# Expert layers that route, place and scatter each sample in turn, with the shared expert as a dense stage

## The chip, the cores and the metric

One NeuronCore of a Trainium2 chip runs the whole program in one launch. The metric is the device time of one execution in microseconds (us), the median of several runs. All values are float32 unless said.

## The reference

A stream h of 8 samples of 333 tokens (256 image, 77 text), each token 256 wide, passes nine layers. After the first, each is `h = h + layer(layernorm(h))`. They are, in order: a token mixer (tok), an attention with relative bias of 16 heads (a0), **an expert layer (f0)**, a banded attention (a1), an int8 product (f1), a local attention (a2), **a second expert layer (f2)**, a rotary attention (a3) and a low-rank feed-forward (f3).

Both expert layers have 8 experts, and each token takes its best 2:

```python
# f0: width 1024, biased, relu
logits = x @ Wr + br;  w = softmax(logits);  keep the top 2, divide by their sum
out = sum_e w[e] * (relu(x @ W1[e] + b1[e]) @ W2[e] + b2[e])
# f2: width 704, gated, no biases, and a shared expert for every token
out = mlp(x, base) + sum_e w[e] * mlp(x, exp[e])
mlp(x) = (silu(x @ w_gate) * (x @ w_up)) @ w_down        # w_gate, w_up side by side: 1408 columns
```

The reference computes all experts for all tokens; the kernel computes only the chosen ones.

## The kernel before

The layers are stages, one after the other, with a barrier of all engines between them. The stream h stays in SBUF, one tile of 128 tokens per column block, three tiles a sample (the third holds 77 tokens). Each engine has its own program in a stage, and semaphores order them. There is no planner; the order of the Python code of an engine is its order of work.

An expert layer (`stage_moe`, L2023) is three stages.

`stage_route` (L1371) loops over the samples. VectorE takes the norm's statistics (`dve_stats`), GpSimd the reciprocal root (`pool_rstd`, L162), VectorE applies it (`dve_apply`, L169), TensorE transposes the tile (L1366), ScalarE copies it out (L1357), TensorE computes 8 logits for each token (L1441, L1444). SyncE stores each normalised sample in DRAM (L1417) and loads the weights of one expert after each (L1572), behind one DMA that zeroes the expert rows in DRAM (L1554). After the loop, VectorE ranks the experts of all 24 tiles at once: 14 steps, five of them of 1536 elements per partition (L1493 to L1498). Each of these small steps waits on a semaphore for the one before it (`ordered`).

`stage_dispatch` (L1625) loads tables, counts with two matmuls how many tokens before each one chose its expert, and works out with some 35 ordered steps the row of each (token, choice) pair, in a list where the experts follow each other in whole blocks of 128. Then GpSimd scatters the samples by indirect DMA, six to a sample (L1612). In f0 it does so inside this stage. In f2 it does so in the next stage, beside the blocks of the shared expert.

`stage_blocks` (L1759) runs blocks of 128 rows: 49 in f0; in f2 it is 24 blocks of the shared expert (as a ninth expert over all padded tokens) and then 49. A block loads x (L1920, on SyncE's queue), transposes it (L1809), multiplies it with the weights of its expert (L1827: x is the stationary side and 352 or 512 columns of weights move), applies bias or gate (L1885, L1867, L1881), transposes the hidden tile (L1816), copies (L1862), multiplies down (L1840) and stores y (L1852, on ScalarE's queue). TensorE's order interleaves the first half of block i with the second half of block i-1.

The next attention stage gathers two rows per token by indirect DMA, and adds them to h with their gates (`Combine`, L1992, L2015), and in f2 also the row of the shared expert (L1999, L2012).

## Time and profile before

| | us |
|---|---|
| median of 3 runs | 3718.57 (3716.44 to 3725.09) |
| the profiled execution, its own time | 3721.49 |
| the span of its profile | 3719.6 |
| TensorE busy | 3104.0 (83% of the span) |
| VectorE / ScalarE / GpSimd busy | 1648.6 / 1294.2 / 348.5 |
| mean granted TensorE clock | 0.883 of full speed |
| bytes moved by DMA | 148.43 MB, mean 40 GB/s |

TensorE is the busiest engine over the whole span, but shares are averages over stages with different limits: the expert layers have long stretches in which it has little to do. The view of the engines' busy time by stretch shows them. In the float32 matmul rows of the trace one `matmul` of the code is two records, so a block of f2 with eight up-products has 16 records of L1827.

### The profile page before, as it was taken

The numbers are of one execution on the slowest core, as the hardware profiler recorded it, in microseconds if no ns is written. First come the engines' busy times: TensorE is split into PE (matmuls) and PEld (weight loads), VectorE is DVE, ScalarE is ACT, GpSimd is POOL, SyncE is SP. The second block draws the span as 40 slices with busy tenths as digits, with TensorE's granted clock in tenths as the row PEclk, the third lists the DMA queues.
The fourth block names the chain that finished last, engine by engine and source line by source line (L and its number), as shares of the span: only waits on it lengthen the run. The fifth ranks groups of instructions, "written<-read, shape, count | busy, mean of one in ns | idle before, by whom it ended". The sixth has DMA issues, their size and how long they took to land. (4 is left out here: it accounts for less than half of the span.)

```text
span 3719.6 us, 49955 instructions
## 1 busy us (share of the span) xinstructions
PE 3104.0 (83%) x15434; PEld 1894.7 (51%) x15435; DVE 1648.6 (44%) x4887; ACT 1294.2 (35%) x3328; POOL 348.5 (9%) x393
## 2 busy tenths in 40 slices
PE   5879999999860799968888275699999969999799
PEld 3545555555450567645556144466666634444344
DVE  3545566555522122227777744311111136666521
ACT  0134444444400111117777031122222226555511
POOL 0000000000004000022100011320000032120000
PEclk8689999999955899989999596799999978888766
DMA  7000000000082211110000006420100020000000
GB/s 136 11 1 1 1 1 1 1 1 1 1 281 92 87 34 32 32 56 23 13 5 1 4 13 239 143 73 31 31 30 31 31 64 24 12 20 1 8 15 15
DMA packets 105706, 148.43 MB, mean 40 GB/s; under 512 B 12776, under 2 KB 89467, under 8 KB 104795
## 3 DMA queue, kind: packets, MB, share of 16 engines
q1 hardware_dynamic: 74987, 96.44, 8.0%
q10 hardware_dynamic: 20464, 25.15, 2.7%
q0 software_dynamic: 10112, 24.99, 2.2%
q8 instruction: 82, 1.34, 0.2%
q14 instruction: 61, 0.50, 0.0%
HBM read 97.03 MB, written 49.50 MB: 39 GB/s over the span
## 5 line engine op out<-in xcount | busy, mean ns | idle before, releaser
L1827 PE MATMUL psum_banks<-f_w_up,f2b_x_t 128*128 x1168 | 360.2, 462 | 0.7 <-ACT f2b_x_t L1847 0.7
L790 ACT ACTIVATE a_s<-a_s,a_neg_max 128x333 f32<-128x333 f32 x384 | 216.8, 565 | 339.2 <-DVE a_neg_max L827 339.2
L2659 ACT ACTIVATE a_e<-psum_banks 128x999 f32<-128x999 f32 x256 | 252.2, 1003 | 138.9 <-PE psum_banks L2589 136.2
L1827 PEld LDWEIGHTS psum_banks<-f_w_up,f2b_x_t 128*128 128x128 f32 x1168 | 217.5, 191 | 110.6 <-issue 3.3
L1881 DVE TENSOR_TENSOR f2b_hid<-psum_banks,f2b_silu 128x352 f32<-128x352 f32 x146 | 76.6, 525 | 335.5 <-PE psum_banks L1827 335.5
L1840 PE MATMUL psum_banks<-f_w_down,f2b_hid_t 128*128 (+1 forms) x876 | 215.5, 388 | 1.2 <-ACT f2b_hid_t L1862 1.2
L827 DVE CUSTOM_DVE_ANT_0 a_s<-psum_banks,a_bias 128x333 f32<-128x333 f32 x384 | 177.9, 501 | 66.3 <-PE psum_banks L706 66.1
L1205 ACT ACTIVATE a_s<-a_s,a_neg_max 128x205 f32<-128x205 f32 (+2 forms) x384 | 192.9, 508 | 23.9 <-DVE a_neg_max L1244 23.9
L2703 DVE TENSOR_REDUCE a_den<-a_e 128x4 f32<-128x1332 f32 x96 | 147.0, 1536 | 109.4 <-ACT a_e L2659 109.4
L1840 PE MATMUL psum_banks<-f_w_down,f0b_hid_t 128*128 x784 | 179.1, 382 | 2.1 <-ACT f0b_hid_t L1862 2.1
L1827 PE MATMUL psum_banks<-f_w_up,f0b_x_t 128*128 x392 | 179.2, 600 | 0.7 <-ACT f0b_x_t L1847 0.7
L1840 PEld LDWEIGHTS psum_banks<-f_w_down,f2b_hid_t 128*128 128x128 f32 (+1 forms) x876 | 154.6, 189 | 41.0 <-issue 25.7
L717 PEld LDWEIGHTS psum_banks<-ident,a_s 128*128 128x128 f32 (+1 forms) x1152 | 135.7, 143 | 76.1 <-ACT a_p_t L782 29.2
L717 PE MATMUL psum_banks<-ident,a_s 128*128 128x128 f32 (+1 forms) x1152 | 160.1, 275 | 17.0 <-ACT a_p_t L782 15.5
L2589 PE MATMUL psum_banks<-a_q_rot_masked,a_k_rot 32*128 32x333 f32 x768 | 169.4, 528 | 3.3 <-DVE a_q_rot_masked L2697 1.7
L2589 PE MATMUL psum_banks<-a_k_t,a_q_plain_masked 32*128 32x333 f32 x768 | 170.1, 523 | 1.2 <-ACT a_e L2659 1.1
L1244 DVE CUSTOM_DVE_ANT_0 a_s<-psum_banks,a_band 128x205 f32<-128x205 f32 (+2 forms) x384 | 145.1, 428 | 55.4 <-PE psum_banks L1097 55.4
L706 PE MATMUL psum_banks<-a_k_t,a_q_t 64*128 64x333 f32 x768 | 160.8, 495 | 1.0 <-DVE a_k_t L848 1.0
L1885 DVE TENSOR_TENSOR f0b_hid<-psum_banks,f0b_b_up 128x512 f32<-128x512 f32 x98 | 67.6, 691 | 206.4 <-PE psum_banks L1827 117.5
L1840 PEld LDWEIGHTS psum_banks<-f_w_down,f0b_hid_t 128*128 128x128 f32 x784 | 146.4, 192 | 21.0 <-issue 2.8
L1862 ACT ACTIVATE f2b_hid_t<-psum_banks 128x512 f32<-128x512 f32 (+2 forms) x219 | 66.8, 378 | 258.7 <-PE psum_banks L1816 258.7
L1117 PE MATMUL psum_banks<-ident,a_s 128*128 128x128 f32 (+1 forms) x896 | 130.1, 280 | 30.8 <-DVE a_p_t L1261 17.0
(372 smaller groups left out, 5230.0 us busy)
## 6 DMA issues: line engine op xcount, KB each, us to landing
f_w_up<-f_wgu_dram SPq DMA_DIRECT2D x9, 1408.0 KB
x_rows_dram<-f_zeros SPq DMA_DIRECT2D x2, 6272.0 KB, 19.6
f2b_x<-x_rows_dram SPq DMA_DIRECT2D x73, 128.0 KB, 2.0
y_rows_dram<-f2b_y ACTq DMA_DIRECT2D x73, 128.0 KB, 1.7
f_w_up<-f_w_dram SPq DMA_DIRECT2D x8, 1024.0 KB
f_w_down<-f_w_dram SPq DMA_DIRECT2D x8, 1024.0 KB
f0b_x<-x_rows_dram SPq DMA_DIRECT2D x49, 128.0 KB, 2.0
y_rows_dram<-f0b_y ACTq DMA_DIRECT2D x49, 128.0 KB, 1.7
```

The lines of the kernel that those rows point to most:

```text
L706: last = nc.tensor.matmul(psum[:, S_BANK + 2 * (f % 2) + x, 0:SEQ], q_t[rows, c, t * P:(t + 1) * P], k_t[rows, c, :], start=True, stop=True)
L717: last = nc.tensor.transpose(psum[0:ROWS[kt], T_BANK + t_bank.slot((g, x, kt)), t * P:(t + 1) * P], s[:, g % 2, x, t, kt * P:kt * P + ROWS ...
L790: last = nc.scalar.activation(part, part, ACT.Exp, bias=neg_max[:, g % 2, t, x:x + 1], scale=-1.0, accum_out=row_sum[:, g % 2, t, x:x + 1])
L827: last = nc.vector.tensor_tensor_reduce(out=s[:, g % 2, x, t, :], in0=psum[:, S_BANK + 2 * (f % 2) + x, 0:SEQ], in1=w.bias[:, 2 * c + x, o ...
L1117: last = nc.tensor.transpose(psum[0:ROWS[kt], b, at * P:(at + 1) * P], s[:, g % 3, strip, t, kt * P:kt * P + ROWS[kt]], ident[:, :])
L1205: nc.scalar.activation(part, part, ACT.Exp, bias=neg_max[:, g % 3, t, strip:strip + 1], scale=-1.0, accum_out=row_sum[:, t, at:at + 1]).th ...
L1244: nc.vector.tensor_tensor_reduce(out=s[:, g % 3, strip, t, lo:hi], in0=psum[:, S_BANK + strip, COLUMN[t]:COLUMN[t] + hi - lo], in1=band[:, ...
L1827: last = nc.tensor.matmul(psum[:, u, 0:HALF], x_t[:, k, :], plan.w_up[:, bass.ds(e, 1), k, u * HALF:(u + 1) * HALF].rearrange("p a f -> p ...
L1840: last = nc.tensor.matmul(psum[:, Y_BANK, 0:D], hid_t[0:CW[c], c, :], plan.w_down[0:CW[c], bass.ds(e, 1), c, :].rearrange("p a d -> p (a d)"),
L2589: last = nc.tensor.matmul(psum[:, BANKS * (f % 2) + x - first, 0:SEQ], own, other, start=True, stop=True)
L2659: nc.scalar.activation(e[:, g % 2, first:first + BANKS, :], psum[:, b:b + BANKS, 0:SEQ], ACT.Exp, scale=SCALE).then_inc(scores_drained, 1)
L2703: nc.vector.tensor_reduce(den[:, t, quad * STRIPS:(quad + 1) * STRIPS], e[:, g % 2, first:first + STRIPS, :], AX.X, ALU.add).then_inc(summ ...
```

## The change

Regions. Each expert now owns a fixed region of 21 blocks (`Plan.REGION`, enough if all tokens chose it) in the two DRAM buffers, 21504 rows each instead of 9344. The row of a pair is the start of its expert's region plus the number of earlier tokens that chose it, which needs no totals. So `stage_sort` replaces `stage_route` and `stage_dispatch`: a loop over the samples, written out in the instruction streams, in which each sample is normalised, routed (`dve_logits`, `dve_choose`), counted (`pe_counts`), placed (`dve_place`) and scattered from SBUF, with no store of x to DRAM. A running count `free` carries from sample to sample. After the last sample, 15 steps on one partition (`dve_list`) write which expert and which row each block has.

Clearing. The two buffers are zeroed once, in `stage_relative` (a0), by two DMAs on SyncE's queue, for both expert layers.

Shared expert. In f2 it leaves the blocks (49 are left) and becomes part of `stage_sort`: the weights are stationary, the 333 tokens of a sample move, so that the hidden tile comes out transposed. Its result is added to h there, and the next stage adds two rows a token instead of three. The weights of the eighth routed expert are loaded in the block stage (`late=1`), as their SBUF space holds the hidden tile.

Blocks. x is loaded from ScalarE's queue, two blocks ahead; the row of a block is read from the list; TensorE waits for the weights of each block's expert (`sets_ready`) instead of for all; the biases of f0 are loaded expert by expert.

The core of the diff:

```diff
@@ stage_relative
+            @block.sync
+            def _(sp):
+                sp.wait_ge(w.bias_loaded, 16 * P // w.COPIES)
+                for dram in (x_rows, y_rows):
+                    sp.dma_start(dram.rearrange("(b p) d -> p b d", p=P),
+                                 h[:, NS, 0, :].unsqueeze(1).broadcast_to([P, Plan.ROWS_ALL // P, D])).then_inc(rows_cleared, 16)
+                sp.wait_ge(rows_cleared, 32)
@@ class Router (steps of VectorE for one sample, each ordered after the one before)
+    STEPS = 27
+    LOGITS, CHOSEN, PLACED, SLOTS, GATES = 1, 12, 20, 24, 27
+    def dve_place(self, dve, n, bank):
+        dve.wait_ge(self.counted, n + 1)
+        for t in range(NT):
+            following = self.free[:, a, t + 1, :] if t + 1 < NT else self.free[:, 1 - a, 0, :]
+            self.ordered(dve, nc.vector.tensor_tensor(following, self.free[:, a, t, :], whole[:, t, :], ALU.add))
+        self.ordered(dve, nc.vector.tensor_tensor(self.place[:, :, :], self.free[:, a, :, :], within, ALU.add))
...
+    def scatter(self, pool, n, xn):
+        pool.wait_ge(self.step, self.STEPS * n + self.SLOTS)
+        for k in range(2):
+            for t in range(NT):
+                self.core.nc.gpsimd.indirect_dma_start(self.x_rows[0:Plan.ROWS_ALL, :], ..., xn[0:ROWS[t], t, :], None)
@@ stage_sort
+            @block.gpsimd
+            def _(pool):
+                norm.pool_rstd(pool, 0)
+                for n in range(NS):
+                    if n + 1 < NS:
+                        norm.pool_rstd(pool, n + 1)
+                    router.scatter(pool, n, xn[n % 2])
@@ stage_sort, TensorE, with a shared expert
+                    up(n, 0)
+                    router.pe_logits(pe, n, x_t[n % 2], ROUTE_BANK)
+                    for c in range(1, FULL):
+                        up(n, c)
+                    router.pe_counts(pe, n, ROUTE_BANK)
+                    up(n, FULL)
+                    for t in range(NT):
+                        down(n, t)
+                        if t < DK and n + 1 < NS:
+                            transpose_x(n + 1, t)
@@ stage_sort, ScalarE
+                    if shared is None:
+                        if n + 1 < NS:
+                            for k in range(DK):
+                                copy_x(n + 1, k)
+                        router.act_exp(act, n)
+                        continue
+                    for c in range(CH):
+                        gate(n, c)
+                        if c == 1:
+                            router.act_exp(act, n)
@@ stage_sort, VectorE
+                def apply(n):
+                    if n < NS:
+                        if n >= 2:
+                            router.until_scattered(dve, n - 1)
+                        norm.dve_apply(dve, xn[n % 2], h[:, n, :, :], n)
+                    if shared is None:
+                        stats(n + 1)
+                        router.dve_logits(dve, n, ROUTE_BANK)
+                        apply(n + 1)
+                        router.dve_choose(dve, n)
+                        router.dve_place(dve, n, ROUTE_BANK)
+                        continue
+                    multiply(n, 0)
+                    router.dve_logits(dve, n, ROUTE_BANK)
+                    multiply(n, 1)
+                    router.dve_choose(dve, n)
+                    multiply(n, 2)
+                    stats(n + 1)
+                    multiply(n, 3)
+                    apply(n + 1)
+                    multiply(n, 4)
+                    router.dve_place(dve, n, ROUTE_BANK)
+                    multiply(n, FULL)
+                    for t in range(NT):
+                        add(n, t)
@@ stage_blocks
-                pe.wait_ge(plan.weights_in, 16 * plan.n_loads)
+                pe.wait_ge(plan.sets_ready, e + 1)
+        def load_x(act, i):
+            act.dma_start(x[:, :], rows(act, plan.x_rows, i)).then_inc(x_loaded, 16)
+            if further:
+                load_x(act, i + 2)
@@ Combine.add
-        for k in range(2 + self.extra):
+        for k in range(2):
```

In TensorE's part of `stage_sort`, `up(n, c)` is four records into a gate bank and four into an up bank (the last chunk, c = 5, holds the 64 gate and 64 up columns that are left, in four records), `down(n, t)` is 12 records for one tile, and its first one waits until all six products of VectorE (`multiply`) are there.

## Rows read from the trace of the kernel before

**Rows 1.** Windows by stage: a0; route and dispatch; blocks; the same for f2
```profile
core 0: us, PE busy (x) PEld busy (x) DVE busy (x) ACT busy (x) POOL busy (x), PEclk, DMA share, GB/s
37.00:1036.10 999.10, 890.81 (x4128) 509.08 (x4128) 568.88 (x1920) 393.13 (x1233) 28.53 (x33) 0.94 0.05 7
1036.10:1220.40 184.30, 51.40 (x202) 45.59 (x202) 46.72 (x148) 10.35 (x20) 56.30 (x66) 0.51 0.57 191
1220.40:1635.40 415.00, 398.10 (x1666) 275.58 (x1666) 88.44 (x147) 73.37 (x148) 0.00 (x0) 0.98 0.13 44
2262.00:2366.60 104.60, 37.33 (x154) 32.50 (x154) 46.80 (x149) 10.35 (x20) 7.95 (x10) 0.52 0.80 281
2366.60:3001.90 635.30, 627.58 (x2628) 434.65 (x2628) 107.63 (x219) 158.32 (x439) 55.21 (x64) 0.99 0.14 44
```

**Rows 2.** Timeline, one block of f2 (start us, us, engine line op)
```profile
2943.15 4.90 PE L1827 MATMUL psum_banks<-f_w_up,f2b_x_t 128*128 x16
2948.10 2.95 PE L1840 MATMUL psum_banks<-f_w_down,f2b_hid_t 128*128 x12
2951.70 4.90 PE L1827 MATMUL psum_banks<-f_w_up,f2b_x_t 128*128 x16
```

**Rows 3.** Timeline, one sample of the routing loops
```profile
1098.88 1.06 DVE L169 TENSOR_SCALAR f0r_xn<-h_stream,f0r_moments,f0r_rstd 128x256 f32 x3
1099.86 1.07 DVE L148 BATCH_NORM_STATS2 f0r_stats<-h_stream 128x6 f32 x3
1100.00 1.54 PE L1366 MATMUL psum_banks<-ident,f0r_xn 128*128 128x128 f32 x6 [1.53 <-DVE f0r_xn L169]
1100.93 0.49 ACT L1357 ACTIVATE f0r_x_t<-psum_banks 128x384 f32<-128x384 f32 x1 [7.01 <-PE psum_banks L1366]
1101.63 0.85 POOL L162 TENSOR_TENSOR f0r_rstd<-f0r_var_eps,minus_half 128x3 f32<-128x3 f32 x1 [7.29 <-DVE f0r_var_eps L156]
...
2329.93 2.73 PE L1441 MATMUL psum_banks<-f2r_w_r,f2r_x_t 128*128 128x8 f32 x12 [0.58 <-ACT f2r_x_t L1357]
```

**Rows 4.** Timeline of dispatch: ordered steps of VectorE of 8 and of 192 elements
```profile
1137.12 0.17 DVE L1710 COPY f0d_prefix<-f0d_prefix 128x8 f32<-128x8 f32 x1
...
1142.86 0.36 DVE L1728 TENSOR_TENSOR f0d_product<-f0d_picked,f0d_place 128x192 f32<-128x192 f32 x1
1143.25 0.35 DVE L1729 TENSOR_REDUCE f0d_slot_f<-f0d_product 128x24 f32<-128x192 f32 x1
```

**Rows 5.** Timeline: the first and last of six indirect DMAs of a sample
```profile
1156.62 1.00 POOL L1612 DMA_INDIRECT x_rows_dram<-f0d_x_tile,f0d_index  x1 [0.84 <-POOL f0d_index L1603]
...
1163.00 0.95 POOL L1612 DMA_INDIRECT x_rows_dram<-f0d_x_tile,f0d_index  x1 [0.30 <-issue]
```

**Rows 6.** DMA issues (KB each, median us from issue to landing)
```profile
x_rows_dram<-f_zeros SPq DMA_DIRECT2D x2, 6272.0 KB, 19.6
x_rows_dram<-f0d_x_tile,f0d_index POOLq DMA_INDIRECT x48, 2.5
```

**Rows 7.** Windows while the clearing or the expert weights run
```profile
1038.00:1058.00 20.00, 6.03 (x24) 5.41 (x24) 3.33 (x16) 1.19 (x3) 1.71 (x2) 0.56 1.03 366
2285.00:2310.00 25.00, 14.36 (x60) 12.48 (x60) 10.68 (x43) 3.56 (x8) 2.62 (x4) 0.50 1.04 387
```

**Rows 8.** Timeline, start of f0's blocks
```profile
1220.46 1.28 ACT L1946 ACT_TABLE_LOAD   x1 [101.86 <-PEq L1664]
...
1236.34 0.69 PE L1809 MATMUL psum_banks<-ident,f0b_x 128*128 128x128 f32 x2 [6.73 <-DMA f0b_x<-x_rows_dram]
```

**Rows 9.** Timeline, local attention: stationary 128x128, 333 columns move
```profile
2220.86 3.63 PE L2294 MATMUL psum_banks<-a_z_t,a_x_t 128*128 128x333 f32 x12 [0.70 <-ACT a_z_t L2321]
```

**Rows 10.** Costliest groups of the page: the gate's product on VectorE
```profile
L1881 DVE TENSOR_TENSOR f2b_hid<-psum_banks,f2b_silu 128x352 f32<-128x352 f32 x146 | 76.6, 525 | 335.5 <-PE psum_banks L1827 335.5
```

**Rows 11.** Timeline, last down-products of f0 and of f2, behind an idle TensorE
```profile
1626.12 5.40 PE L1840 MATMUL psum_banks<-f_w_down,f0b_hid_t 128*128 x16 [2.08 <-ACT f0b_hid_t L1862]
...
2995.61 3.05 PE L1840 MATMUL psum_banks<-f_w_down,f2b_hid_t 128*128 x12 [1.25 <-ACT f2b_hid_t L1862]
```

More of the change, by code:

```diff
@@ L1420, in _ @@
+                if shared is not None:
+                    shared.load(sp)
+                for e in range(plan.EXPERTS - plan.late):
                     plan.load_expert(sp, e)
-                sp.wait_ge(xn_stored, 16 * NS)
-                plan.wait_cleared(sp)
             @block.gpsimd
             def _(pool):
-                nc.gpsimd.memset(plan.zeros[:, :], 0.0).then_inc(plan.zeros_ready, 1)
                 norm.pool_rstd(pool, 0)
-                with pool.Fori(0, NS) as n:
-                    norm.pool_rstd(pool, n + 1)
+                for n in range(NS):
+                    if n + 1 < NS:
+                        norm.pool_rstd(pool, n + 1)
+                    router.scatter(pool, n, xn[n % 2])
@@ new lines, in project, with up @@
+                def project(bank, n, at):
+                    for k in range(DK):
+                        last = nc.tensor.matmul(psum[:, bank, 0:SEQ], shared.w_up[:, k, at:at + P],
+                                                x_t[n % 2][:, k, 0:SEQ], start=(k == 0), stop=(k == DK - 1))
+                    return last
+                def up(n, c):
+                    g, u = CH * n + c, FULL * n + c
+                    if g >= 2:
+                        if (g - 2) % CH == FULL:
+                            pe.wait_ge(hid_ready, g - 1)
+                        else:
+                            pe.wait_ge(silu_ready, g - 1)
+                    if c == FULL:
+                        project(G_BANK + g % 2, n, 2 * FULL * P).then_inc(g_filled, 1)
+                        return
+                    project(G_BANK + g % 2, n, c * P).then_inc(g_filled, 1)
+                    if u >= 2:
+                        pe.wait_ge(hid_ready, CH * ((u - 2) // FULL) + (u - 2) % FULL + 1)
+                    project(U_BANK + u % 2, n, (FULL + c) * P).then_inc(u_filled, 1)
@@ new lines, in down @@
+                def down(n, t):
+                    fill = NT * n + t
+                    if t == 0:
+                        pe.wait_ge(hid_ready, CH * (n + 1))
+                    if fill >= 2:
+                        pe.wait_ge(y_added, fill - 1)
+                    for c in range(CH):
+                        low = LOW if c == FULL else 0
+                        last = nc.tensor.matmul(psum[0:ROWS[t], Y_BANK + fill % 2, 0:D],
+                                                hid_t[low:P, c, t * P:t * P + ROWS[t]], shared.w_down[low:P, c, :],
+                                                start=(c == 0), stop=(c == CH - 1))
+                    last.then_inc(y_filled, 1)
@@ new lines, in gate @@
+                def gate(n, c):
+                    g = CH * n + c
+                    act.wait_ge(g_filled, g + 1)
+                    if g >= 2:
+                        act.wait_ge(hid_ready, g - 1)
+                    low, size = (LOW, shared.rest) if c == FULL else (0, P)
+                    nc.scalar.activation(silu[g % 2][low:P, :], psum[0:size, G_BANK + g % 2, 0:SEQ],
+                                         ACT.Silu).then_inc(silu_ready, 1)
+                for k in range(DK):
+                    copy_x(0, k)
@@ L1493, in _ @@
-                ordered(nc.vector.tensor_tensor(tied[:, :, :, :], other, own, ALU.is_equal))
-                ordered(nc.vector.tensor_tensor(tied[:, :, :, :], tied[:, :, :, :],
-                                                lower[:, :, :].unsqueeze(1).broadcast_to(wide), ALU.mult))
-                ordered(nc.vector.tensor_tensor(ahead[:, :, :, :], other, own, ALU.is_gt))
-                ordered(nc.vector.tensor_tensor(ahead[:, :, :, :], ahead[:, :, :, :], tied[:, :, :, :], ALU.add))
-                ordered(nc.vector.tensor_reduce(flat(plan.ahead), ahead[:, :, :, :], AX.X, ALU.add))
@@ L2958, in _, with build @@
                                                 ALU.add).then_inc(dve_drained, 1)
-def build(nc, a, out, skew, rows):
-    tables = [a["moe_" + x] for x in ("is_token", "above", "ones", "earlier", "starts", "numbers")]
+def build(nc, a, out, skew, x_rows, y_rows):
+    tables = [a["moe_" + x] for x in ("is_token", "above", "ones", "earlier", "starts", "numbers", "regions")]
     with ExitStack() as ctx:
```

788 lines of the change are left out of this document (381 added, 407 removed).

## The prediction

> **What bounds the kernel now.** The windows by stage come first, as they show that TensorE's 83% is an average over two kinds of stage [rows 1]. In the block stages TensorE is the bound: 398 of 415.0 us busy in f0, 628 of 635.3 us in f2, at a granted clock of 0.98 and 0.99. In route and dispatch nothing is: in 184.3 us (f0) and 104.6 us (f2) TensorE is busy 51 and 37 us at half clock (0.51, 0.52: the 1.2 GHz level), VectorE 47 us. Those stages are chains of waits. The timelines give the prices of the steps: a block of f2 [rows 2], one routed sample [rows 3], the ordered steps [rows 4], the scatters [rows 5]. The change is made on these two kinds: it takes 24 blocks out of the second, and gives TensorE their work in the first.
>
> **Part 1, the blocks of f2.** A block takes 2951.70 - 2943.15 = 8.55 us with TensorE full [rows 2]. 24 fewer: -205 us.
>
> **Part 2, the sort stage of f2 (before 104.6 us).** TensorE per sample: up-products 44 records of 333 columns. Twelve such records in one go took 3.63 us, 0.30 each with the drain at the end [rows 9]; the 16 records of 352 columns recur with the down-products 4.95 us later, under 0.30 each [rows 2]; I take 0.283: 12.5 us. Logits: 2.73 us at half clock [rows 3], 1.4 at full; counts 0.5. Up phase 14.4 us. Down-products 36 records, 12 in 2.88 to 2.95 [rows 2]: 8.6; transposes 1.54 at half clock [rows 3], so about 0.9. Sum 23.9.
>
> VectorE's own chain is as long, and the down-products wait for its end. A product costs 0.53 [rows 10], an ordered step 0.17 + 0.03 = 0.20 where it is small and 0.39 for 192 elements [rows 4]. `dve_choose` is 8 small and 5 wide steps: 3.55; `dve_place` 11 small: 2.2. Before choose it needs the exponentials, which ScalarE does after gate 1. Gate 1's bank is full at 4.8 (U0 at 2.3, logits to 3.7, G1); its silu ends at 5.4. A switch of the function table to Exp, 1.28 [rows 8], makes the exponentials ready at about 7.0. Then: choose 3.55, product 0.5, statistics 1.7 and rstd 0.85 + 0.2 beside one product, apply 1.06 [rows 3], product 0.5, place 2.2, product 0.5. That ends at 18.6, when TensorE has stood still for 4.2 us. The clock then falls: behind 2.08 us of idling, 16 records took 5.40 instead of 16 x 0.24 = 3.8, and they were not yet through when the stage ended; behind 1.25 us 12 records took 3.05, hardly slower than 2.95 [rows 2, 11]. I charge 1.8 per sample. Period: 18.7 + 9.5 + 1.8 = 30.0, times 8 = 240. In front: tables and 2.1 MB of shared weights behind 11 issues, at 366 GB/s [rows 7] some 6 us, in all 12, and 2.5 for the half clock of the first products; behind: last addition and barrier 2. Sum 256.5, so +152 us. Scatters (8 us of GpSimd per sample) have a whole period. The 15 list steps lie beside the last down-products.
>
> By the Trainium skill (ScalarE: Activation LUTs, "What ACT_TABLE_LOAD costs") a switch to another set costs about 2.66 us, as a drain of 1.38 goes with the load. The trace has the 1.28 alone; by the page each sample would be 1.4 longer, an estimate of 11 us more. ScalarE would bear that on the path VectorE waits for, so this rule speaks against the change; its chance is below.
>
> **Part 3, the sort stage of f0 (before 184.3 us).** No matmuls cover anything here. VectorE's own period: statistics 1.7, logits 0.65, apply 1.06, then transposes, two copies one behind the other and the exponentials, 3.4 (1.54 + 2 x 0.49 + the exponentials + waits [rows 3]), choose 3.55, counts 0.5, place 2.2: 13.1. But GpSimd's program has `pool_rstd(n+1)` behind `scatter(n-1)`. From the slots of sample n-1: 0.9 to start, 1163.00 + 0.95 - 1156.62 = 7.3 for six DMAs [rows 5], 1.05 for the rstd; and `until_scattered` lets the buffer go 2.5 us after the last issue [rows 6], at 9.8. So apply starts 9.9 behind the previous slots, and the next slots come 1.06 + 3.4 + 3.55 + 0.5 + 1.6 later: a period of 20.0, not 13.1. First slots at 19.5 (start 5.8 for the tables, then 13.7), six periods to 139.5, the last sample without apply 9.2, its scatter 8.2, barrier 1: 158 us. The expert weights, 16.8 MB, hold the DMA engines for about 50 us of it [rows 7], so two or three scatters land late; nearest row 2.5 us to landing [rows 6] against 19.6 for a DMA of 6 MB, so between 0 and some 10 us each. I take 4 in all: 162, so -22 us.
>
> The Trainium skill (DMA: Bandwidth & Descriptors, "Queues, rings and completion order") says that each engine takes turns between its rings packet by packet, which points to the low end of those bounds.
>
> **Part 4, the start of the blocks.** TensorE stood 6.7 us for the second x behind 5 MB of biases on one queue [rows 8]. Now expert 0's share (0.6 MB) comes first and x has another queue: -4, against +2 for the first x, which ScalarE issues behind its 1.28 us table load, and +2 in f2. Sum 0.
>
> **Part 5, small costs.** Per block TensorE gets one register wait more, ScalarE one list read and the x load. ScalarE is busy 158 of 635 us and TensorE's queue is never empty in steady state [rows 1], so the cover is there: 0 to 0.15 us x 98 blocks, taken at 2. The attention behind f2 loses three additions before its first statistics: -1.
>
> **Part 6, the clearing.** 44 MB instead of 6.4: 19.6 x 168/49 x 2 = 134 us [rows 6] on queues that are busy 5% of the time from 37 to 1036 us, most of it a0 [rows 1]. It slows nothing if engines run as fast beside it: the three applies at 1098.88 took 1.06, 0.35 each, while the weights came at full DMA share [rows 3, 7], and a step of 192 elements took 0.36 without that load [rows 4]. I take 0. If its cover is gone (instruction fetch for the long written-out code of a0 also goes by DMA), it costs up to the 134 us.
>
> **Sum.** -205 + 152 - 22 + 0 + 2 - 1 = -74 us against the profiled execution of 3721.5 (span 3719.6 and 1.9 around it): 3647.5. That execution is 2.9 above the median of the runs, so I give 3645.
>
> **The rivals.**
> A. The clock holds in f2's sort stage. For it: 1.25 us of idling cost nothing; against: 2.08 us did, and here it is 4.2 [rows 11]. It takes off 8 x 1.8: 3631.
> B. Each table switch costs its drain too (the page above). For: the order of the code. Against: no row shows it. 3645 + 11 = 3656.
> C. Scatters starve under the weight loads. If GpSimd's DMAs land 10 us later for three samples of f0, each delays an apply: 3675. For: DMA share 1.04 while weights load [rows 7]. Against: in f2 the scatters have 15 us of slack.
> D. Slower: the clearing stalls a0. Place: the first 134 us of a0. Price: those 134 us of work run longer by a factor; 74/134 = 0.55, so it decides from a slowdown of 1.55 on, and at 2 the time is 3779. Against: [rows 7].
> E. The dense stage gives nothing: VectorE's chain per sample so long that a period reaches (205 + 104.6 - 16.5)/8 = 36.6 us, where f2 is even. 27 ordered steps would each have to cost 0.24 us more than [rows 4] show. 3697, still faster by f0's part.
>
> **Chances.** Forecast 0.48, A 0.17, B 0.12, C 0.15, D 0.04, E 0.04. D alone is slower. Within 0.2% (7 us, what a measurement can tell) needs D or E in part. Faster 0.93, same 0.02, slower 0.05. Around the forecast the unknown ends are -14 (A), -4 (no late scatter), -6 (bias start) and +30 (C), +11 (B), +13 (small costs): 3612 to 3690.
>
> **What would show it.** Right: 49 blocks of 8.55 in f2; in its sort stage a period near 30, with TensorE idle about 4 us ahead of each first down-product, released by VectorE's last product, and half clock behind it; two table loads a sample; in f0 a period near 20, in which the apply waits for rstd or the scatter's DMA. Wrong: a period of 28 (A) or over 32 in f2; 13 or over 25 in f0; in a0 any group with a longer mean in its first 134 us. The prediction fails if the sort stage of f2 takes over 330 us or a0 grows by more than 30.

## The result and the profile after

The kernel after took 3621.49 us (median of 4 runs, 3615.74 to 3625.58) against 3717.51 us (3708.66 to 3725.09) for the kernel before in the same session. The ratio is 0.9741, 95% interval 0.9715 to 0.9768. The forecast was 3645 in 3612 to 3690. In the profiled executions the span went from 3719.6 to 3623.7 us, 95.9 us less, where the sum had 74.

The windows of the profile by stage, kernel after: a0; f0's sort stage; f0's blocks; f2's sort stage; f2's blocks; a3. Columns as in [rows 1].

```profile
core 0: us, PE busy (x) PEld busy (x) DVE busy (x) ACT busy (x) POOL busy (x), PEclk, DMA share, GB/s
37.00:1042.40 1005.40, 899.61 (x4128) 513.77 (x4128) 569.30 (x1920) 393.69 (x1233) 28.61 (x33) 0.93 0.18 51
1042.40:1207.20 164.80, 44.42 (x176) 36.52 (x176) 70.84 (x311) 10.14 (x25) 54.72 (x56) 0.51 0.38 136
1207.20:1618.40 411.20, 395.89 (x1666) 274.28 (x1666) 88.64 (x147) 73.34 (x149) 0.00 (x0) 0.98 0.14 44
2245.20:2501.20 256.00, 215.05 (x816) 146.33 (x816) 103.29 (x383) 54.29 (x90) 54.09 (x56) 0.88 0.26 90
2501.20:2936.20 435.00, 421.95 (x1764) 291.94 (x1764) 72.24 (x147) 105.69 (x295) 0.00 (x0) 0.99 0.11 35
2936.20:3415.80 479.60, 423.46 (x2832) 190.40 (x2832) 309.18 (x552) 282.07 (x329) 93.30 (x103) 0.90 0.06 16
```

The same view of the kernel before for a3, the rotary attention behind f2, which had no row ahead of the prediction:

```profile
3001.90:3511.50 509.60, 443.20 (x2832) 197.56 (x2832) 317.94 (x576) 282.33 (x329) 92.94 (x103) 0.86 0.07 21
```

Each stage is cut where SyncE issues its first DMA. By stage, in us:

| stage | before | after | difference | forecast |
|---|---|---|---|---|
| up to f0 (a0 above all) | 1036.9 | 1042.5 | +5.5 | 0 |
| f0 sort | 183.5 | 164.8 | -18.7 | -22 |
| f0 blocks | 415.0 | 411.1 | -3.9 | -4 + 2 + 1 |
| f2 sort | 103.8 | 256.0 | +152.2 | +152 |
| f2 blocks | 635.3 | 435.0 | -200.3 | -205 + 2 + 1 |
| a3 | 509.6 | 479.5 | **-30.1** | **-1** |
| a1, f1, a2, f3 | 835.4 | 834.8 | -0.6 | 0 |
| sum | 3719.6 | 3623.7 | -95.9 | -74 |

(The second +1 in the block rows is half of the 2 us that part 5 took for small costs.) Without a3 the kernel gained 65.8 us of the 73 forecast. The rest of the gain comes from a stage in which the change only takes out one pass of additions and the loads of the rows that it added. Its two window rows say two things: VectorE has 24 instructions less (552 against 576), some 9 us of them, and the same 2832 matmuls keep TensorE busy for 423 us instead of 443, at a granted clock of 0.90 instead of 0.86.

Timeline, kernel after, two blocks of f2, answering [rows 2]:

```profile
2894.27 4.90 PE L1947 MATMUL psum_banks<-f_w_up,f2b_x_t 128*128 x16
2899.22 2.95 PE L1960 MATMUL psum_banks<-f_w_down,f2b_hid_t 128*128 x12
2902.82 4.90 PE L1947 MATMUL psum_banks<-f_w_up,f2b_x_t 128*128 x16
```

The period is 2902.82 - 2894.27 = 8.55 us, as before. The written-out list read, the register waits and the x load through ScalarE cost the steady state nothing.

Timeline, kernel after, one sample of f2's sort stage: ScalarE's table switches, VectorE's last product, the down-products, and those of the next sample:

```profile
2355.69 0.45 ACT L1801 ACTIVATE f2s_silu<-psum_banks 128x333 f32<-128x333 f32 x1 [3.13 <-PE psum_banks L1729]
2356.16 1.28 ACT L1527 ACT_TABLE_LOAD   x1
2357.45 0.22 ACT L1527 ACTIVATE f2r_prob<-f2r_logit 128x24 f32<-128x24 f32 x1
2357.70 1.28 ACT L1801 ACT_TABLE_LOAD   x1
2358.99 0.45 ACT L1801 ACTIVATE f2s_silu<-psum_banks 128x333 f32<-128x333 f32 x1
...
2368.31 0.51 DVE L1834 TENSOR_TENSOR f_w_up<-psum_banks,f2s_silu 64x333 f32<-64x333 f32 x1
2368.87 4.69 PE L1757 MATMUL psum_banks<-f2h_w_down,f_w_up 128*128 128x256 f32 x12 [3.81 <-DVE f_w_up L1834]
...
2398.15 5.79 PE L1757 MATMUL psum_banks<-f2h_w_down,f_w_up 128*128 128x256 f32 x12 [3.81 <-DVE f_w_up L1834]
```

The reader is to see the bracket of the last two rows: TensorE stands still for 3.8 us each sample until VectorE's last product comes, and the twelve down-products behind it take 4.69 to 5.79 us instead of 2.95, partly or wholly at half clock. From the first sample's down-products (2276.97) to the last's (2489.85) seven periods take 212.9 us, 30.4 each.

Timeline, kernel after, f0's sort stage: VectorE's slots, GpSimd's first scatter and VectorE's next applies, against [rows 3, 5]:

```profile
1107.19 0.17 DVE L1594 TENSOR_SCALAR f_slot<-f0r_slot_f 128x6 uint32<-128x6 f32 x1
1108.16 1.05 POOL L1607 DMA_INDIRECT x_rows_dram<-f0s_xn,f_slot  x1 [13.08 <-DVE f_gate_of_pair L1599]
1117.15 1.06 DVE L169 TENSOR_SCALAR f0s_xn<-h_stream,f0s_moments,f0s_rstd 128x256 f32<-128x256 f32 x3 [6.86 <-DMA x_rows_dram<-f0s_xn,f_slot]
...
1136.72 1.06 DVE L169 TENSOR_SCALAR f0s_xn<-h_stream,f0s_moments,f0s_rstd 128x256 f32<-128x256 f32 x3 [6.84 <-DMA x_rows_dram<-f0s_xn,f_slot]
```

The apply starts 1117.15 - 1107.19 = 9.96 us behind the slots of the sample before it (9.9 in the prediction), released by the scatter's DMA, and comes every 19.6 us (20.0).

Timeline, kernel after, TensorE at the start of f0's blocks (two rows) and of f2's (one), against [rows 8]:

```profile
1214.80 0.69 PE L1928 MATMUL psum_banks<-ident,f0b_x 128*128 128x128 f32 x2 [22.14 <-DMA f0b_x<-x_rows_dram]
...
1222.36 0.44 PE L1928 MATMUL psum_banks<-ident,f0b_x 128*128 128x128 f32 x2 [0.77 <-DMA f0b_x<-x_rows_dram]
```
```profile
2508.31 0.69 PE L1928 MATMUL psum_banks<-ident,f2b_x 128*128 128x128 f32 x2 [9.53 <-DMA f2b_x<-x_rows_dram]
```

The wait of 6.73 us for the second x is 0.77. The first x is there 7.6 us into f0's blocks and 7.1 us into f2's, against 2.1 us in both cases before (1222.57 - 1220.46, 2368.70 - 2366.62).

### The profile page after: what moved, and what is told of

It is laid out like the page before. It is cut to its first block and busy times, and to the rows that moved or that the text cites. A ratio compares the mean times of both kernels' runs of the same rounds, so it can differ in the third digit from the quotient of the medians.

```text
span 3623.7 us, 48295 instructions
## 1 busy us (share of the span) xinstructions
PE 3054.8 (84%) x15206; PEld 1851.9 (51%) x15207; DVE 1685.2 (47%) x5190; ACT 1285.9 (35%) x3260; POOL 338.6 (9%) x365
## 3 DMA queue, kind: packets, MB, share of 16 engines
q8 instruction: 90, 1.47, 0.2%
## 5 line engine op out<-in xcount | busy, mean ns | idle before, releaser
L1947 PE MATMUL psum_banks<-f_w_up,f2b_x_t 128*128 x784 | 242.1, 462 | 0.7 <-ACT f2b_x_t L1967 0.6
L1947 PEld LDWEIGHTS psum_banks<-f_w_up,f2b_x_t 128*128 128x128 f32 x784 | 146.1, 191 | 74.8 <-issue 2.9
L727 PE MATMUL psum_banks<-ident,a_s 128*128 128x128 f32 (+1 forms) x1152 | 161.3, 277 | 16.8 <-ACT a_p_t L792 15.5
L727 PEld LDWEIGHTS psum_banks<-ident,a_s 128*128 128x128 f32 (+1 forms) x1152 | 136.7, 144 | 75.7 <-ACT a_p_t L792 29.1
L2007 DVE TENSOR_TENSOR f2b_hid<-psum_banks,f2b_silu 128x352 f32<-128x352 f32 x98 | 51.4, 525 | 234.1 <-PE psum_banks L1947 234.1
L1960 PE MATMUL psum_banks<-f_w_down,f2b_hid_t 128*128 (+1 forms) x588 | 144.7, 388 | 1.4 <-ACT f2b_hid_t L1986 1.4
L1986 ACT ACTIVATE f0b_hid_t<-psum_banks 128x512 f32<-128x512 f32 x98 | 53.2, 594 | 245.5 <-DVE f0b_y L2022 244.8
L828 DVE TENSOR_SCALAR a_s<-a_s,a_inv_sum 128x333 f32<-128x333 f32 x384 | 133.7, 391 | 6.8
L1127 PEld LDWEIGHTS psum_banks<-ident,a_s 128*128 128x128 f32 (+1 forms) x896 | 99.2, 144 | 72.6 <-DVE a_p_t L1271 24.1
```

The source lines that it names most:

```text
L727: last = nc.tensor.transpose(psum[0:ROWS[kt], T_BANK + t_bank.slot((g, x, kt)), t * P:(t + 1) * P], s[:, g % 2, x, t, kt * P:kt * P + ROWS ...
L1127: last = nc.tensor.transpose(psum[0:ROWS[kt], b, at * P:(at + 1) * P], s[:, g % 3, strip, t, kt * P:kt * P + ROWS[kt]], ident[:, :])
L1947: last = nc.tensor.matmul(psum[:, u, 0:HALF], x_t[:, k, :], plan.w_up[:, bass.ds(e, 1), k, u * HALF:(u + 1) * HALF].rearrange("p a f -> p ...
L1960: last = nc.tensor.matmul(psum[:, Y_BANK, 0:D], hid_t[0:CW[c], c, :], plan.w_down[0:CW[c], bass.ds(e, 1), c, :].rearrange("p a d -> p (a d)"),
```

## The experiments

All start from the kernel after unless it is said otherwise. Ratios are to the kernel before, timed on the same chip in the same session. Where two ratios are subtracted, the difference carries both intervals, 12 to 15 us in all, so what one stage gained is read from the profiles beside it. In a3 "wait" is TensorE's idle time ahead of the transposes of `a_xn`.

### The third pass: left out of before

```diff
-        self.adds = NT * (2 + self.extra)
+        self.adds = NT * 2
...
-        for k in range(2 + self.extra):
+        if self.extra:
+            dve.wait_ge(self.extra_loaded[a], 16 * (n // 2 + 1))
+        for k in range(2):
             if k:
                 dve.wait_ge(self.added, self.adds * n + k * NT)
-            if k == 2:
-                dve.wait_ge(self.extra_loaded[a], 16 * (n // 2 + 1))
```

> The kernel before, with the third pass of additions left out of a3's combine (so the shared expert's rows are not added to the stream); their loads, y_extra, stay, and VectorE still waits for them. Nothing else is changed: the shared expert still runs as blocks. Theory V: a3 falls by about 30 us, from 509.6 to near 480, total near 3690. Rival L (the loads): a3 stays at 509, total near 3718. Rival D (the wait alone): a3 falls by 9 us, total near 3709.

This kernel leaves the shared expert's rows out of the stream; its work is otherwise the same. Ratio 0.9936 (0.9914 to 0.9958), that is 24 us (16 to 32). a3 in its profile: 472.2 us, 37 less than in before's. The loads of the shared rows are still there and the gain comes all the same: theory V stands against L and D. The single profile shows more than the timed runs do: it is of the shortest of five executions, with 3677.3 us where their median is 3686.8.

### The third pass: put back into after

```diff
-        for k in range(2):
+        for k in range(2 + self.third):
...
+                if k == 2:
+                    nc.vector.tensor_scalar(stream, stream, 0.0, None, ALU.add).then_inc(self.added, 1)
+                    continue
```

> The kernel after, with a third pass of three VectorE instructions per sample put back into a3's combine (each adds 0.0 to the stream, 128x256, about 0.4 us, as long as the additions that the change took away); no extra load. The change made a3 30.1 us shorter (509.6 to 479.5 us) where the forecast had 1 us. Theory V: the third pass stands in the chain that TensorE waits for at each sample (idle ahead of the transposes of a_xn 2.51 us before, 1.39 after), and the longer idle stretch also lengthens the time at half clock; putting the pass back makes a3 some 30 us longer, near 509 us, idle back at 2.5 us, total near 3650 us. Rival L (the loads of the shared rows and SyncE's waits): a3 stays within 2 us of 479.5, total near 3621. Rival D (the wait alone counts, and the rest of the 30 us came from elsewhere): a3 longer by 8 x 1.1 = 9 us, near 489, total near 3630.

Ratio 0.9781 (0.9758 to 0.9805) against 0.9741: 15 us, give or take 13. a3 490.5 us, near what rival D forecast and 19 short of before's. So far this spoke for D, against the experiment above.

### Both kernels and this one, profiled again

> The kernel before, unchanged, profiled once more. Open: a3 took 509.6 us in its one profile, though the kernel after with the third pass put back takes 490.5 us with nearly the same waits. Theory R (the half-clock stretches fall differently from execution to execution): a3 comes out shorter than in the first profile, between 490 and 507 us, with less half-clock time. Rival P (something of before costs those 19 us each time, such as the loads of the shared rows): a3 within 3 us of 509.6.

> The kernel after, unchanged, profiled once more, for the scatter of a3 and a0 between executions. Theory R: a3 within 5 us of 477 (the profiles of kernels with the same a3 gave 479.5, 476.9, 477.1, 477.2, 477.1), a0 between 1036 and 1043. Rival P: a0 1042.5 again, which would be a cost of the clearing.

> The kernel after with the third pass of VectorE put back into a3 (as in third_added, where a3 took 490.5 us), profiled once more. Theory R: a3 between 486 and 505 us, so that its spread reaches that of before. Rival P: 490.5 within 2 us, apart from before's 509.6.

One execution each: a3 took 505.7, 481.6 and 490.9 us. The two profiles of one kernel lie 0.4 to 4 us apart, not 19: theory R does not bridge the gap (505.7 is inside its 490 to 507, but the clear distance to 490.9 remains). Rival P had before within 3 us of 509.6, which 505.7 misses by a little, but its point holds: something of before costs most of those 19 us each time. The timeline of third_added shows what: its third pass is shorter than the one in before.

```profile
3137.34 0.69 DVE L2103 TENSOR_SCALAR h_stream<-h_stream 128x256 f32<-128x256 f32 x3
```
```profile
3149.08 1.09 DVE L2012 TENSOR_TENSOR h_stream<-a3c_y_extra,h_stream 128x256 f32<-128x256 f32 x3
```

The first row is of third_added, the second of before: three one-input instructions take 0.69 us, three additions of two tensors 1.09.

### The third pass with its true length

```diff
-                    nc.vector.tensor_scalar(stream, stream, 0.0, None, ALU.add).then_inc(self.added, 1)
+                    nc.vector.tensor_tensor(stream, h[0:ROWS[t], NS, t, :], stream, ALU.add).then_inc(self.added, 1)
```

> The kernel after with the third pass of VectorE put back into a3's combine once more, now as additions of two tensors (stream plus a tile of zeros, 128x256), as in before: in third_added the pass ran as one-input instructions and took 0.69 us a sample, in before 1.09 us. Open: a3 took 490.5 and 490.9 us in two profiles of third_added, but 509.6 and 505.7 us in two of before. Theory V3 (a3's length follows from the wait ahead of the transposes, 2.11 us there, 2.51 us in before, and the granted clock falls further with it: 0.91 and 0.87): the wait is 2.5 us again, the clock 0.87, a3 between 503 and 511 us, total near 3649. Rival P (loads of the shared rows, or another part of before): the wait is 2.5 us, but a3 stays between 489 and 495 us, total near 3635.

a3 504.4 us, ratio 0.9816 (0.9797 to 0.9835): (0.9816 - 0.9741) x 3716 = 28 us above after, give or take 12. That is theory V3 (clock 0.89 where it had 0.87). The loads have little part in it: this kernel has none of them, and its a3 is 1.3 and 5.2 us short of before's two.

### The additions moved out of the chain

```diff
-                            if i == 25:
+                            if i == 15:
                                 combine.add(dve, n + 2)
```

> The kernel after, with a3's combine of the sample two ahead (six VectorE instructions, 2.6 us) moved from slot 25 of the loop to slot 15, where VectorE has gaps; statistics and apply stay in slots 26 and 29. The third pass of additions turned out worth 11 us of a3 when put back (479.5 to 490.5 us) and 37 us when left out of before (509.6 to 472.2 us), against 9 us of wait. Theory V2: the wait of TensorE ahead of the transposes of a_xn (1.39 us a sample) is VectorE's chain, and each microsecond of it is paid once as a wait and once or twice more as half clock; moving 2.6 us out of it takes the wait to between 0 and 0.3 us: 6 samples by 1.2 = 7 us of wait and 5 to 12 us of clock, a3 near 463 us, total near 3606. Rival M (the additions, earlier, push the softmax sums behind them late, which TensorE's mixing waits for): a3 as long as before or longer, total 3621 or more. Rival C2 (a3's length is set by where the half-clock stretches fall from run to run, not by the wait): a3 anywhere in 472 to 485 us, interval overlapping with after.

Ratio 0.9701 (0.9673 to 0.9729), a3 466.3 us: 13 us of a3 where theory V2 had 16. By the ratios it is (0.9741 - 0.9701) x 3716 = 15 us below after, give or take 15; the profiles say it more firmly, as the six with after's a3 lie at 476.9 to 481.6 us.

The chain as TensorE sees it, one boundary of each kernel (timelines of before, third_added, after, and a3_add_early, where the wait ahead of these transposes is gone):

```profile
3216.01 0.52 PE L2536 MATMUL psum_banks<-ident,a_xn 128*128 128x128 f32 x3 [2.51 <-DVE a_xn L169]
```
```profile
3203.45 0.52 PE L2609 MATMUL psum_banks<-ident,a_xn 128*128 128x128 f32 x3 [2.12 <-DVE a_xn L169]
```
```profile
3196.51 0.52 PE L2604 MATMUL psum_banks<-ident,a_xn 128*128 128x128 f32 x3 [1.39 <-DVE a_xn L169]
```
```profile
3185.13 0.55 PE L2604 MATMUL psum_banks<-ident,a_xn 128*128 128x128 f32 x3
```

And the windows over four samples of the steady part of a3, for before, third_true, third_added, after, before_no_third and a3_add_early:

```profile
3154.60:3396.70 242.10, 226.37 (x1416) 98.35 (x1416) 158.11 (x289) 141.04 (x164) 43.32 (x47) 0.87 0.05 15
```
```profile
3086.30:3325.10 238.80, 223.12 (x1416) 96.63 (x1416) 158.03 (x289) 141.14 (x164) 43.34 (x47) 0.89 0.04 12
```
```profile
3084.80:3315.60 230.80, 216.66 (x1416) 93.98 (x1417) 156.43 (x289) 140.91 (x164) 43.36 (x47) 0.91 0.05 13
```
```profile
3081.10:3308.90 227.80, 216.56 (x1417) 94.84 (x1418) 153.73 (x277) 140.88 (x164) 43.49 (x47) 0.91 0.05 13
```
```profile
3136.10:3356.00 219.90, 208.71 (x1416) 91.26 (x1416) 153.58 (x277) 140.66 (x164) 43.28 (x47) 0.95 0.06 17
```
```profile
3079.20:3291.00 211.80, 198.61 (x1420) 88.09 (x1417) 156.97 (x277) 140.31 (x165) 43.40 (x46) 1.00 0.05 13
```

The same 1416 to 1420 matmuls in each row. Read as one table (us per sample is the window through 4; idle is all idle time of TensorE per sample, the window less its busy time, through 4):

| kernel | third pass | wait | idle | clock | us per sample | a3 |
|---|---|---|---|---|---|---|
| before | 1.09 | 2.51 | 3.9 | 0.87 | 60.5 | 509.6, 505.7 |
| third_true | 1.09 | 2.51 | 3.9 | 0.89 | 59.7 | 504.4 |
| third_added | 0.69 | 2.12 | 3.5 | 0.91 | 57.7 | 490.5, 490.9 |
| after | none | 1.39 | 2.8 | 0.91 | 57.0 | 479.5, 481.6 |
| before_no_third | none | 1.38 | 2.8 | 0.95 | 55.0 | 472.2 |
| a3_add_early | moved | 0 | 3.3 | 1.00 | 52.9 | 466.3 |

At full clock, in a3_add_early, the matmuls of a sample keep TensorE busy for 198.61 / 4 = 49.7 us. What is more than that in the other rows is idle time and half clock. Before's 60.5 are 49.7, 3.9 of idling and 6.9 of half clock; third_true's 59.7 are 49.7, 3.9 and 6.1; after's 57.0 are 49.7, 2.8 and 4.5. So the 1.1 us that the pass costs in each sample's chain was paid two and a half times (third_true against after) to three times (before against after): once as a wait, the rest as half clock. The five other profiles with after's a3 have 55.8 to 57.0 us per sample, and against the shortest of them it is near four, so the factor is known only roughly.

The wait for `a_xn` is not the only one. In every kernel TensorE also waits 1.47 us a sample for `a_o_t`, and in a3_add_early two more waits came in, for `a_swapped`, which after does not have. Timelines of after and of a3_add_early:

```profile
3210.69 0.83 PE L2615 MATMUL psum_banks<-a_q_t,a_swap 128*128 128x333 f32 x2 [1.47 <-DVE a_o_t L2794]
```
```profile
3219.96 0.83 PE L2615 MATMUL psum_banks<-a_k_t,a_swap 128*128 128x333 f32 x2 [0.86 <-DVE a_swapped L2745]
```

So theory V2 was right about the clock and not about the wait: TensorE idles 3.3 us a sample there, more than the 2.8 of after, and the whole gain is clock. Rival M was right that the additions, earlier, make other steps of VectorE late, and wrong about the total.

Nor does the same wait always bring half clock. Two samples of after, one behind the other, both with the waits of 1.39 and 1.47 us:

```profile
3134.90:3196.50 61.60, 58.72 (x354) 25.63 (x355) 38.51 (x70) 35.29 (x41) 11.25 (x13) 0.84 0.04 12
3196.50:3248.80 52.30, 49.44 (x355) 22.05 (x355) 38.46 (x70) 35.18 (x41) 11.25 (x13) 1.00 0.05 14
```

Behind before's waits of 2.51 us the clock was at half in each of the four samples (0.50 from 3156.60 to 3163.30, for one); behind 1.39 us it was in some and not in others.

### The last product of the dense stage first

```diff
                     multiply(n, 4)
-                    router.dve_place(dve, n, ROUTE_BANK)
                     multiply(n, FULL)
+                    router.dve_place(dve, n, ROUTE_BANK)
```

> The kernel after, with VectorE's last product of a sample in f2's sort stage (hidden chunk 5) moved ahead of the placing (7 small instructions with waits between, of which 2.2 us stand ahead of that product). Forecast theory: in that stage TensorE stands idle 3.8 us a sample because VectorE comes late with the last product, and the clock falls behind it. With the product first, the idle stretch shrinks to 1.6 to 2.2 us and the half clock goes: 2 us of wait and 2 to 4 us of clock a sample, the stage goes from 256 to between 208 and 240 us, point 225, total near 3590. Rival K (the half clock comes at this rhythm anyway): only the wait goes, 8 x 2 = 16 us, stage 240, total near 3605. Rival W (the placing, now ahead of the three additions into the stream, holds TensorE's third down-product or the next sample's first product instead): stage within 5 us of 256, total near 3621.

(The placing is 11 ordered steps, not 7; 2.2 us is their length.) Ratio 0.9667 (0.9644 to 0.9691), the stage 222.3 us, the timeline of one sample and the next:

```profile
2324.72 3.05 PE L1757 MATMUL psum_banks<-f2h_w_down,f_w_up 128*128 128x256 f32 x12 [1.59 <-DVE f_w_up L1834]
...
2375.56 3.05 PE L1757 MATMUL psum_banks<-f2h_w_down,f_w_up 128*128 128x256 f32 x12 [1.57 <-DVE f_w_up L1834]
```

Two periods in 50.84 us: 25.4 each, against 30.4. The wait went from 3.8 to 1.6 us, 2.2 less, and the down-products run at full clock again (3.05 us), which gives the other 2.8. 25.4 is the 23.9 of TensorE's work in part 2 plus the wait. Rivals K and W fall. It also shows rival A of the prediction from the other side: with 3.8 us of idling the clock falls at every sample, with 1.6 at none.

### f0's sort stage two samples ahead

```diff
-        xn = [sb(f"xn{a}", [P, NT, D]) for a in range(2)]
+        xn = [sb(f"xn{a}", [P, NT, D]) for a in range(3)]
...
-                    if n + 1 < NS:
-                        norm.pool_rstd(pool, n + 1)
+                    if n + 2 < NS:
+                        norm.pool_rstd(pool, n + 2)
                     router.scatter(pool, n, xn[n % 3])
...
-                        stats(n + 1)
                         router.dve_logits(dve, n, ROUTE_BANK)
                         apply(n + 1)
+                        stats(n + 2)
```

(The order and the third buffer are f0's alone. In place of one semaphore that counts all scatters there are three, one for each sample number modulo 3.)

> The kernel after, with f0's sort stage one sample deeper: statistics and POOL's reciprocal root of sample n+2 stand ahead of the scatters of sample n, and xn has three buffers, so that no sample waits for scatters just issued. Forecast theory: the period of 19.6 us is POOL's order and the wait for scattered rows (VectorE idle 6.9 us ahead of each apply), VectorE's own chain being 13.1 us. The period falls to 13.1 us, six of them by 6.5: the stage goes from 164.8 to about 125 us, total near 3582. Rival S (the scatters themselves are the limit: 7.6 us of POOL a sample, landing 2.5 us behind, or weights still loading until 55 us into the stage): period 16 or more, stage over 140 us. Rival B (the blocks behind it start no earlier, since they wait for something else): the stage is shorter and the first blocks longer by the same.

Ratio 0.9607 (0.9583 to 0.9630), the stage 117.4 us. Timeline, the applies of two samples:

```profile
1089.01 1.12 DVE L169 TENSOR_SCALAR f0s_xn<-h_stream,f0s_moments,f0s_rstd 128x256 f32<-128x256 f32 x3
...
1101.65 1.11 DVE L169 TENSOR_SCALAR f0s_xn<-h_stream,f0s_moments,f0s_rstd 128x256 f32<-128x256 f32 x3
```

Period 12.6 us, no bracket: VectorE's own chain (13.1 in part 3) is now the bound, and GpSimd's order together with the two buffers was what held it. The edit changes both at once. Neither was run alone. In the rows of after the reciprocal root is ready at 1116.47 and the buffer is free for the apply at 1117.15, so by an estimate from these rows either alone would have left the period within 0.7 us of the old one. Rival S falls, though the first 55 us of the stage still load the 16.8 MB of weights; rival B too, the blocks take 409.6 us.

### The clearing twice

```diff
-                for dram in (x_rows, y_rows):
+                for i, dram in enumerate((x_rows, y_rows) * 2):
+                    if i == 2:
+                        sp.wait_ge(rows_cleared, 32)
...
-                sp.wait_ge(rows_cleared, 32)
+                sp.wait_ge(rows_cleared, 64)
```

> The kernel after, with the clearing of the two row tensors in a0 done twice, one behind the other (88 MB instead of 44, about 260 us of the DMA engines). a0 with what is ahead of it took 1036.9 us in before and 1042.5 in after. Forecast theory: the clearing is hidden, for nothing in a0's samples uses DMA; a0 stays within 4 us of 1041, total near 3621. Rival D (each clearing costs a0 the 5.6 us that it grew by): near 1048, total 3627. Rival D2 (the clearing delays instruction fetch or the like over its whole length): a0 longer by over 10 us.

Ratio 0.9734 (0.9705 to 0.9763), and 1036.8 us up to f0, 0.2 below the low end of what was expected. The windows of 200 to 460 us, first with 88 MB being written, then of before:

```profile
200.00:460.00 260.00, 231.73 (x1103) 130.85 (x1104) 146.50 (x515) 112.47 (x340) 11.68 (x13) 0.97 1.02 340
```
```profile
200.00:460.00 260.00, 231.60 (x1102) 130.69 (x1103) 146.65 (x515) 112.34 (x340) 11.69 (x13) 0.97 0.00 1
```

DMA engines full in one, idle in the other, and the same instructions in the same time on every engine. The 5.5 us of a0 are no cost of the clearing: up to f0 the ten profiles with the single clearing (after's among them) took 1033.5 to 1042.6 us, the three without it 1032.4 to 1038.2.

### Two more table switches a sample

```diff
                         if c == 1:
                             router.act_exp(act, n)
+                        if c == 3:
+                            nc.scalar.activation(router.spare[:, :, :], router.is_token[:, :, :], ACT.Exp)
```

> The kernel after, with one more exponential a sample in f2's sort stage, on a table tile, its result unused, behind the silu of chunk 3: two more table loads of ScalarE a sample (1.28 us each by the trace), plus the exponential's 0.2 us. Theory N: ScalarE has slack between the silus and a switch costs its 1.28 us there, so the two more are partly hidden: the last silus come up to 2.8 us late, VectorE's last product stands behind apply and the placing anyhow: the stage goes from 256 to at most 266 us, point 259, total near 3624. Rival B2 (each switch costs 2.66 us, drain included, and all of it is in the chain): 8 x 5.5 = 44 us more, stage 300 us, total 3665. Rival B1 (1.28 each, all in the chain): 8 x 2.8 = 22 us, stage 278, total 3643.

Ratio 0.9736 (0.9705 to 0.9767), the stage 257.4 us against 256.0 and 257.0 in after's two profiles. Timeline of its ScalarE, and the wait of TensorE behind it:

```profile
2297.27 1.28 ACT L1820 ACT_TABLE_LOAD   x1
2298.56 0.22 ACT L1820 ACTIVATE f2r_spare<-f2r_is_token 128x24 f32<-128x24 f32 x1
2298.79 1.28 ACT L1802 ACT_TABLE_LOAD   x1
...
2305.51 5.76 PE L1758 MATMUL psum_banks<-f2h_w_down,f_w_up 128*128 128x256 f32 x12 [3.82 <-DVE f_w_up L1838]
```

Theory N: 2.8 us more on ScalarE and the wait of TensorE is 3.82 as before. At this place a switch is free. The two of the change itself stand at another place, ahead of the exponentials that VectorE waits for; what they cost there was not varied.

### The three moves together

> The kernel after, with three edits together: VectorE's last product ahead of the placing in f2's sort stage (alone: stage 256.0 to 222.3 us, ratio to before 0.9667), f0's sort stage two samples ahead with three buffers of xn (alone: 164.8 to 117.4 us, ratio 0.9607), and a3's combine in slot 15. Theory: the stages follow each other without overlap, so the gains add: 34 + 47 us and what a3 gives (12 to 20 us by theory V2, 0 by its rivals): total 3621 - 81 - 15 = 3525, between 3518 and 3542. Rival: gains of one stage are given back in the next through the clock (a stage begins warmer or cooler): over 3550.

Ratio 0.9495 (0.9466 to 0.9524), 3531.4 us: 90 us below the kernel after. The stages are those of the single runs: f0 sort 117.4, f2 sort 222.1, a3 466.3 us. The single gains over after's ratio (0.0134, 0.0074 and 0.0040) add to 0.0248, which would be 0.9493. Nothing is given back as far as the stages of the profile show; the sum of the ratios carries the intervals of all of them.

## Why the prediction was right, and where not

- **The number.** 3621.49 lies inside the stated range, but not by what the range was made of. The low ends that the prediction names are A (-14), no late scatter (-4) and the bias start (-6). A was false, scatters did land late, and what the second x gained went back to the late first x. The 30 us of a3 that brought the time down stand in no term, so that the range held them is luck. (The named ends add up to 3621 and 3699; the stated 3612 to 3690 lies 9 us below both, and no term says why.)
- **Part 1** (-205): right. 24 blocks less, 8.55 us each.
- **Part 2** (+152): the stage came out at 256.0 us, 256.5 forecast, and the period at 30.4, 30.0 forecast. TensorE's work per sample, 23.9, is confirmed by f2_product_first (25.4 less a wait of 1.6). The two terms on top were off against each other: wait 3.8 instead of 4.2, half clock 30.4 - 23.9 - 3.8 = 2.7 instead of 1.8. The stage's head and tail came out shorter by as much, 256.0 - 8 x 30.4 = 12.8 instead of 16.5. So the total of this part is closer than its terms, which is luck in part. Also, the steps of VectorE as the text lists them, with the reciprocal root beside one product, end at 18.1 and not 18.6; that is 3.7 us of idling, and 3.8 was measured.
- **Part 3** (-22): -18.7. The order of GpSimd and the scatter's landing set the period as worked out, 19.6 instead of 20.0. The late landings under the weight loads are two waits of 10.31 and 8.70 us instead of 6.86, together 5.3 where 4 was taken. What makes the 3 us of difference is the end: from the last slots (1194.24) to the end of the stage it is 13.0 us, where the prediction had 8.2 for the scatter and 1 for the barrier; the six DMAs start 0.95 us behind the slots and the last one lands at 1204.50. So rival C (+30) is false; the scatters of f0 landed 6.4 us behind their issue at most. The Trainium skill's rule of turns packet by packet (DMA: Bandwidth & Descriptors, "Queues, rings and completion order"), which pointed to the low end, agrees with that.
- **Part 4** (0): by the stage table the sum is right to 1 us (-3.9 in f0, and +4.9 in f2 when 24 blocks of 8.55 are taken off), its terms are not. The wait for the second x fell by 6.0, not 4, and the first x is late by 5.5 and 5.0 us, not 2 and 2. What evens it out is in no term: in f0 a wait of 1.38 us behind the second x is gone too, and the second block's eight up-products take 3.66 us instead of 4.33. Nor is the reason given for the late x the right one. ScalarE issues it 1.0 us into f0's blocks (1208.18) and 0.8 us into f2's (2502.00), during the table load and not behind it; it is the landing that takes some 6 us there, where the median of all 49 is 2.1. SyncE's queue loads biases or the eighth expert's weights at that time; that these delay it was not tested.
- **Part 5**: the blocks kept their 8.55, so the 2 us for small costs were not needed. **The step that failed is the last term of this part: "the attention behind f2 loses three additions before its first statistics: -1".** The additions go at each of the eight samples, not at the first alone, and at each they stood in the chain that TensorE waits for: 1.1 us x 8 = 9 us of wait. Half clock behind the longer wait cost one and a half times as much again and more. Measured in place of the 1 us: 24 us (before_no_third), 28 us (third_true), 30.1 in the two profiles. No row of a3 was read; its wait of 2.51 us per sample was there in the trace of before.
- **Part 6** (0): right, and with twice the volume too.
- **Rivals.** A (clock holds) is false at 3.8 us of idling. B is false as a cost of the sum, as the stage needs no 11 us more; in the rows of the stage a silu ends at 2356.14, the load starts at 2356.16, takes 1.28 us, and the exponential starts 0.01 us behind it. The 2.66 us of the Trainium skill (ScalarE: Activation LUTs, "What ACT_TABLE_LOAD costs") does not show here: from the silu's end to the exponential's start it is 1.31 us, and the measurement decides. D is false by clear_twice. E is false: the period is 30.4, not 36.6.

What stays open: in a3 before_no_third and after have the same work for TensorE and VectorE and the same wait (1.38 us), but clocks of 0.95 and 0.91 and 472.2 against 479.5 us; the five other profiles with after's a3 lie at 476.9 to 481.6. Where exactly the half-clock stretches fall, and why 1.4 us of waiting brings one in some samples only, was not controlled by any run.

## What to carry to other kernels

When an edit takes instructions off an engine, look for every stage they stand in, not only the one it is about, and ask of each whether the busiest engine waits for them: the bracket ahead of its first instruction of an iteration tells that at once. A short wait of TensorE in each iteration can cost more than its length, where half clock follows it: 1.1 us less of it a sample was worth two and a half to three times that in a3, and 2.2 us less (3.8 to 1.6) was worth 5.0 in f2's sort stage. It is no fixed price, as waits of 1.4 to 1.6 us often brought no half clock at all. Such a wait can be had by moving a small step of VectorE behind the product that TensorE needs. Where VectorE is the one that waits, GpSimd's next small step ahead of its queue of indirect DMAs, with one buffer more, did it. In an otherwise idle stretch of the DMA engines 88 MB of writes cost nothing here.

## What the runs showed of the hardware

- Short waits came with a lower mean clock of TensorE although it was busy for 93 to 95% of the time. Over four samples of 53 to 60 us in a3 the mean clock was 0.87 to 0.89 with waits of 2.51 and 1.47 us a sample, 0.91 with 2.12 and 1.47, and 0.91 to 0.95 with 1.39 and 1.47.
- The sum of the idle time does not tell it: with 3.3 us a sample in waits of at most 1.47 us (a3_add_early) the clock was 1.00, with 2.8 us in waits of 1.39 and 1.47 us (after) 0.91.
- In the denser f2 stage a wait of 1.6 us every 25 us cost no clock, while 3.8 us every 30 us did each time (down-products 4.69 to 5.79 us instead of 2.95 to 3.05).
- Eighty-eight megabytes written at 340 GB/s over 260 us changed no engine's busy time by more than 0.2 us.
- On VectorE three instructions of 128x256 with one tensor input and a constant took 0.69 us, three additions of two tensors 1.09 us.
